# Mask product, normalisations and gate transposes of a gated cross-attention and expert layer

**Profiler page.** The page is one execution under the profiler, slowest core; times in us unless marked ns, Lnnn a source line. Parts: engine busy times, 40 slices in busy tenths (PEclk is TensorE's granted clock), DMA queues, the critical chain, the costliest instruction groups (busy, mean ns, idle before and its releaser), DMA issues.

```text
span 1021.0 us, 28199 instructions
## 1 busy us (share of the span) xinstructions
PE 929.7 (91%) x8690; PEld 694.3 (68%) x8691; DVE 698.6 (68%) x1796; ACT 550.4 (54%) x1575; POOL 629.5 (62%) x665
## 2 busy tenths in 40 slices
PE   6899999999999999999999998189999999999993
PEld 6678877777777777777777776146666666666662
DVE  6669899999999999999999978323333333333331
ACT  3567766666666766766766665034343343434331
POOL 2757667867777776776776774435545555555552
PEclk9899999999999999999999999589999999999997
DMA  6212231321221221321221221013333333333432
GB/s 220 60 34 67 68 79 32 77 69 30 77 68 31 80 65 33 84 58 36 81 58 48 58 59 39 26 34 62 56 51 57 57 58 55 56 58 52 62 53 26
DMA packets 94484, 60.58 MB, mean 59 GB/s; under 512 B 54699, under 2 KB 87171, under 8 KB 94435
## 3 DMA queue, kind: packets, MB, share of 16 engines
q1 hardware_dynamic: 78754, 41.25, 14.9%
q0 software_dynamic: 15680, 18.69, 11.4%
HBM read 36.57 MB, written 18.29 MB: 54 GB/s over the span
## 4 chain that ended last, share of the span: by engine, by line
DMA 28%; PE 24%; issue 17%; DVE 16%; ACT 9%; POOL 3%; SPq 1%; DVEq 1%; ACTq 1%; POOLq 0%
DMA out_dram<-o,pair 26%; PE bank L369 5%; PE bank L371 5%; PE bank L370 5%; ACT e L617 3%; PE bank L423 3%; DVE qp L809 3%; DVE nmx L757 2%; ACT oTh L624 2%; DVE vl L842 2%; PE bank L562 1%; PE bank L413 1%; PE bank L445 1%; PE bank L464 1%; POOL pair_list L1098 1%
## 5 line engine op out<-in xcount | busy, mean ns | idle before, releaser
L617 ACT ACTIVATE e<-bank,nmx 128x77 f32<-128x77 f32 x512 | 124.1, 329 | 145.4 <-DVE nmx L757 145.3
L1111 POOL DMA_INDIRECT out_dram<-o,pair x71 | 112.1, 1579 | 140.0 <-ACT o L708 87.2
L922 DVE TENSOR_TENSOR xTl<-bank,xTh 128x256 bf16<-128x256 f32 x71 | 30.2, 425 | 218.4 <-ACT xTh L692 218.4
L1061 POOL TENSOR_TENSOR qt<-qs,cst 128x256 f32<-128x256 f32 x128 | 97.1, 778 | 56.7 <-DVE tok L915 30.9
L692 ACT ACTIVATE xTh<-bank 128x256 f16<-128x256 f32 x71 | 27.2, 383 | 191.3 <-PE bank L531 191.3
L1073 POOL TENSOR_TENSOR ql<-qp,qh 128x512 bf16<-128x512 f32 x64 | 81.9, 1279 | 67.4 <-ACT qh L642 67.1
L423 PE MATMUL bank<-cst,e 128*77 128x128 f32 x512 | 84.7, 288 | 16.4 <-ACT e L617 16.4
L763 DVE TENSOR_TENSOR pTl<-bank,pTh 77x512 bf16<-77x512 f32 x128 | 86.8, 678 | 15.3 <-ACT pTh L609 15.2
L609 ACT ACTIVATE pTh<-bank 77x512 f16<-77x512 f32 x128 | 77.0, 601 | 36.3 <-PE bank L423 36.1
L1106 POOL DMA_INDIRECT xin<-xn_rows,pair x71 | 69.9, 984 | 38.2 <-issue 20.1
L369 PE MATMUL bank<-kbd,qh 128*128 128x308 f16 x256 | 76.2, 298 | 4.9 <-DMA kbd<-kst 3.6
(11 more groups left out here) (204 smaller groups left out, 3137.6 us busy)
## 6 DMA issues: line engine op xcount, KB each, us to landing
stage<-in_L_ffn_w_kernel_dram SPq DMA_DIRECT2D x32, 256.0 KB
kbd<-kst SPq DMA_DIRECT2D x128, 38.5 KB, 2.2
xin<-in_x_dram SPq DMA_DIRECT2D x16, 256.0 KB
stage<-in_L_ffn_wo_kernel_dram SPq DMA_DIRECT2D x16, 256.0 KB
xres<-in_x_dram SPq DMA_DIRECT2D x16, 256.0 KB
out_dram<-xres SPq DMA_DIRECT2D x16, 256.0 KB, 2.2
xn_rows<-xn SPq DMA_DIRECT2D x16, 256.0 KB, 2.4
cin<-in_ctx_dram SPq DMA_DIRECT2D x16, 77.0 KB
```

The source lines that it names most:

```text
L617: last = nc.scalar.activation(e[:, j % 2, cols], bS[j % 2][:, cols], ACT.Exp, bias=nmx[:, j % 2, h:h + 1])
L1061: Q.tensor_tensor(qt2[:, a, :], qs[:, 1 - a, :], cst[:, col:col + S], ALU.mult).then_inc(s["qt2_done"], 1)
L1111: Q.indirect_dma_start(out, bass.IndirectOffsetOnAxis(pair[:, kk, 0:1], 0), yw[:, kk % 2, :], None, compute_op=ALU.add).then_inc(s["scatte ...
```

**Old kernel.**

| what | value |
|---|---|
| median of the runs | 1021.9 us |
| the profiled execution, its own time | 1023.14 us |
| span of its trace | 1021.0 us |
| TensorE (PE) busy | 929.7 us, 91% |
| VectorE (DVE) busy | 698.6 us, 68% |
| ScalarE (ACT) busy | 550.4 us, 54% |
| GpSimd (POOL) busy | 629.5 us, 62% |
| PE busy in 260 to 340 us | 76.79 of 80 us, granted clock 1.00 |
| PE busy in 340 to 420 us | 75.75 of 80 us, granted clock 1.00 |
| PE busy in 680 to 1021 us (experts) | 319.54 of 341 us, granted clock 0.98 |

**Task.**

```python
x = x + tanh(g_xattn[0]) * xattn(_layernorm(x), ctx, ctx, lens, ...)
x = x + tanh(g_ffn[0]) * ffn(_layernorm(x), ...)

# xattn: q_in, k_in, v_in are layer-normed again with gain and bias
q = rope((q_in @ Wq + bq) as heads); k = rope((k_in @ Wk + bk) as heads); v = (v_in @ Wv + bv) as heads
scores = einsum('bhqd,bhkd->bhqk', q, k) / sqrt(64)
scores = where(arange(77) < length, scores, -inf)
out = softmax(scores) @ v;  return out as rows @ Wo + bo

# ffn
gate_logits = x @ gate_kernel; top 2 of 8; weights = softmax of the two
out = sum over the two of weight * (silu(x @ w0) * (x @ w1)) @ wo2
```

**Modification.** The mask lives in a tile of 128 rows, of which row 0 holds the values and the others zeros; one product with a full 128x128 of ones over all 308 columns opens the accumulation of each unit, ahead of the waits for q and k. Three normalisations go from VectorE, as subtract and multiply, to ScalarE, as multiply and add, with the shift computed by a small VectorE instruction. The transposes of the second normalised rows go from the end of step 6 on bank `bP1` to the middle of step 7 on `bP0`. GpSimd's wait for the routing goes behind its rotation products, and the record stores behind the q remainder. The pairs of rotation products on GpSimd (`qt2`, and `kt2` in the same way) become one instruction each. On ScalarE the second normalisation stands in step 6 ahead of the copy `oTh`, the copy `x2T` in step 7 behind it, the first normalisation at the end of step 0 and, for the first sequence, ahead of the split of the weights; the zeroing of the mask tile stands on GpSimd ahead of the first power.

```diff
-        maskr = sb("maskr", [1, B, SK], bf16)
+        maskr = sb("maskr", [P, B, SK], bf16)
...
-        P0 = {"Q3": 0, "Tx": 1, "Q0": 1, "Q1": 1, "Q2": 1}
-        P1 = {"G": -2, "V1": 0, "Tc": 1, "K0": 1, "R": -2, "V0": 1, "X2": -1, "K1": 1}
+        P0 = {"Q3": 0, "Tx": 1, "Q0": 1, "Q1": 1, "Q2": 1, "X2": -1}
+        P1 = {"G": -2, "V1": 0, "Tc": 1, "K0": 1, "R": -2, "V0": 1, "K1": 1}
...
 def tensor_step(pe, b, j):
                 wait(pe, "exp_done", n - 1)
+                mrow = maskr[:, b, :] if isinstance(b, int) else maskr[:, bass.ds(b, 1), :].squeeze(1)
+                nc.tensor.matmul(dst, ones[:, :], mrow.unsqueeze(1).broadcast_to([P, HG, SK]), start=True, stop=False,
+                                 skip_group_check=True)
                 if t == 0:
                     wait(pe, "q_ready", b * G + g + 1)
                     wait(pe, "k_placed", (b * 2 + g // 2 + 1) * HG * 16)
-                mrow = maskr[0:1, b, :] if isinstance(b, int) else maskr[0:1, bass.ds(b, 1), :].squeeze(1)
                 for a in range(2):
                     last = mm3(pe, dst, qh[:, g, a, cols], ql[:, g, a, cols], kh[:, g // 2, g % 2, a, :], kl[:, g // 2, g % 2, a, :],
-                               a == 0, False, check=False)
-                for h in range(HG):
-                    last = nc.tensor.matmul(dst[:, h * SK:(h + 1) * SK], ones[0:1, :], mrow, start=False, stop=True,
-                                            skip_group_check=True)
+                               False, a == 1, check=False)
...
+            if j == 7 and has(b - 1):
+                wait(pe, "p0_free", turn(P0, "X2", b, -1))
+                wait(pe, "xn2_done", b * T)
+                for t in range(T):
+                    for k in range(KC):
+                        last = nc.tensor.transpose(bP0[:, (t * KC + k) * P:(t * KC + k + 1) * P], xn2[:, t, k * P:(k + 1) * P], ident)
+                last.then_inc(s["p0_full"], 1)
...
             if j == 0 and has(b - 2):
                 wait(pe, "p1_free", turn(P1, "G", b, -2))
+                wait(pe, "p0_free", turn(P0, "X2", b - 1, -1) + 1)
...
-            if j == 6 and has(b - 1):
-                wait(pe, "p1_free", turn(P1, "X2", b, -1))
-                wait(pe, "xn2_done", b * T)
...
-                        last = nc.tensor.transpose(bP1[:, (t * KC + k) * P:(t * KC + k + 1) * P], xn2[:, t, k * P:(k + 1) * P], ident)
-                last.then_inc(s["p1_full"], 1)
...
 def scalar_step(act, b, j):
+            if j == 6 and has(b - 1):
+                wait(act, "ln2_shift", b)
+                wait(act, "xn_out", (b - 1) * 16)
+                if has(b - 2):
+                    wait(act, "p0_full", turn(P0, "X2", b - 1, -1) + 1)
+                for t in range(T):
+                    nc.scalar.activation(xn2[:, t, :], xres[:, t, :], ACT.Identity, bias=nb2[:, t:t + 1],
+                                         scale=rstd2[:, t:t + 1]).then_inc(s["xn2_done"], 1)
...
+            if j == 7 and has(b - 1):
+                wait(act, "p0_full", turn(P0, "X2", b, -1) + 1)
+                nc.scalar.activation(x2T[:, :, :, :].rearrange("p t k q -> p (t k q)"), bP0[:, :], ACT.Copy).then_inc(s["p0_free"], 1)
...
-            if j == 6 and has(b - 1):
-                wait(act, "p1_full", turn(P1, "X2", b, -1) + 1)
-                nc.scalar.activation(x2T[:, :, :, :].rearrange("p t k q -> p (t k q)"), bP1[:, :], ACT.Copy).then_inc(s["p1_free"], 1)
...
+            if j == 0 and has(b + 1):
+                wait(act, "ln1_shift", (b + 2) * 2)
+                for t in range(T):
+                    nc.scalar.activation(xin[:, t, :], xin[:, t, :], ACT.Identity, bias=nb[:, t:t + 1], scale=rstd[:, t:t + 1]).then_inc(s["xn_done"], 1)
+                nc.scalar.activation(cin[0:SK, :], cin[0:SK, :], ACT.Identity, bias=nb[0:SK, 2:3], scale=rstd[0:SK, 2:3]).then_inc(s["xn_done"], 1)
...
 def _(act):
+            scalar_step(act, *NORM0[1])
             act.wait_ge(s["scales_ready"], 1)
...
 def vector_step(dve, b, j):
             if j == 0 and has(b + 1):
-                for t in range(T):
-                    V.tensor_scalar(xin[:, t, :], xin[:, t, :], mv[:, t, 0:1], rstd[:, t:t + 1], ALU.subtract, ALU.mult).then_inc(s["xn_done"], 1)
-                V.tensor_scalar(cin[0:SK, :], cin[0:SK, :], mv[0:SK, 2, 0:1], rstd[0:SK, 2:3], ALU.subtract, ALU.mult).then_inc(s["xn_done"], 1)
+                wait(dve, "xn_done", (b + 1) * 3)
+                V.scalar_tensor_tensor(nb[:, 0:T], mv[:, 0:T, 0], -1.0, rstd[:, 0:T], ALU.mult, ALU.mult).then_inc(s["ln1_shift"], 1)
+                V.scalar_tensor_tensor(nb[0:SK, 2:3], mv[0:SK, 2, 0:1], -1.0, rstd[0:SK, 2:3], ALU.mult, ALU.mult).then_inc(s["ln1_shift"], 1)
...
             if j == 5 and has(b - 1):
-                wait(dve, "xn_out", c * 16)
...
-                for t in range(T):
-                    V.tensor_scalar(xn2[:, t, :], xres[:, t, :], mv2[:, t, 0:1], rstd2[:, t:t + 1], ALU.subtract, ALU.mult).then_inc(s["xn2_done"], 1)
+                wait(dve, "xn2_done", c * T)
+                V.scalar_tensor_tensor(nb2[:, :], mv2[:, :, 0], -1.0, rstd2[:, :], ALU.mult, ALU.mult).then_inc(s["ln2_shift"], 1)
...
 def gpsimd_step(pool, b, j):
-            if j == 7 and has(b - 2):
-                wait(pool, "route2", (b - 1) * NR2)
...
-                for a, col in ((0, C_SINN), (1, C_SIN)):
-                    Q.tensor_tensor(qt2[:, a, :], qs[:, 1 - a, :], cst[:, col:col + S], ALU.mult).then_inc(s["qt2_done"], 1)
+                Q.tensor_tensor(qt2[:, :, :], qs[:, ::-1, :], sines, ALU.mult).then_inc(s["qt2_done"], 1)
...
-            if j == 7 and has(b - 2):
-                store_records((0, 1))
             for g, rel in due(b, j, Q_AT, 3):
                 c = b + rel
+                if j == 7 and has(b - 2):
+                    wait(pool, "route2", (b - 1) * NR2)
                 wait(pool, "q_hi", c * G + g + 1)
                 Q.tensor_tensor(ql[:, g, :, :], qp[:, :, :], qh[:, g, :, :], ALU.subtract).then_inc(s["q_ready"], 1)
+            if j == 7 and has(b - 2):
+                store_records((0, 1))
...
 def _(pool):
             Q.memset(mhalf[:, :], -0.5).then_inc(s["zeroed"], 1)
+            Q.memset(maskr[:, :, :], 0.0).then_inc(s["zeroed"], 1)
```

More of the change, by code:

```diff
@@ L109, in flamingo @@
         xres, xn2 = sb("xres", [P, T, D], f32), sb("xn2", [P, T, D], f32)
+        nb, nb2 = sb("nb", [P, 3], f32), sb("nb2", [P, T], f32)
         st2, mv2 = sb("st2", [P, T, 6], f32), sb("mv2", [P, T, 2], f32)
@@ L142, in flamingo @@
                  "x_in xres_in w_in x1_out xn_out list_filled list_out "
-                 "ln1 ln1_pow xn_done ln2 ln2_pow xn2_done "
+                 "ln1 ln1_pow ln1_shift xn_done ln2 ln2_pow ln2_shift xn2_done "
                  "p0_full p0_free p1_full p1_free xT_hi cT_hi v_hi "
@@ L496, in tensor_step @@
                 q_products(pe, b, rel, g)
-            if j == 6 and has(b - 1):
-                wait(pe, "p1_free", turn(P1, "X2", b, -1))
-                wait(pe, "xn2_done", b * T)
-                for t in range(T):
-                    for k in range(KC):
-                        last = nc.tensor.transpose(bP1[:, (t * KC + k) * P:(t * KC + k + 1) * P], xn2[:, t, k * P:(k + 1) * P], ident)
-                last.then_inc(s["p1_full"], 1)
         def tensor_tile(pe, it, k):
@@ L583, in _ @@
             pe.wait_ge(s["mask_ready"], 1)
-            pe.wait_ge(s["zeroed"], 7)
+            pe.wait_ge(s["zeroed"], 8)
             pe.wait_ge(s["const_ready"], 2)
@@ L667, in scalar_step @@
                 wait(act, "kt1_done", c * 2 + half)
-                wait(act, "kt2_done", (c * 2 + half) * 2)
+                wait(act, "kt2_done", c * 2 + half)
                 for i in range(4):
@@ L677, in scalar_step @@
                 wait(act, "qt1_done", c * G + g)
-                wait(act, "qt2_done", (c * G + g) * 2)
+                wait(act, "qt2_done", c * G + g)
                 for a in range(2):
@@ L806, in vector_step @@
                 wait(dve, "qt1_done", c * G + g + 1)
-                wait(dve, "qt2_done", (c * G + g + 1) * 2)
+                wait(dve, "qt2_done", c * G + g + 1)
                 wait(dve, "q_ready", c * G + g)
@@ L829, in vector_step @@
                 wait(dve, "ln2_pow", b)
-                wait(dve, "xn_out", c * 16)
-                if has(b - 2):
-                    wait(dve, "p1_full", turn(P1, "X2", b, -2) + 1)
-                for t in range(T):
-                    V.tensor_scalar(xn2[:, t, :], xres[:, t, :], mv2[:, t, 0:1], rstd2[:, t:t + 1], ALU.subtract, ALU.mult).then_inc(s["xn2_done"], 1)
+                wait(dve, "xn2_done", c * T)
+                V.scalar_tensor_tensor(nb2[:, :], mv2[:, :, 0], -1.0, rstd2[:, :], ALU.mult, ALU.mult).then_inc(s["ln2_shift"], 1)
             for _, rel in due(b, j, (X_AT,)):
@@ L974, in _ @@
             dve.wait_ge(s["const_ready"], 2)
-            V.tensor_tensor(maskr[:, :, :], cst[0:1, C_K:C_K + SK].unsqueeze(1).broadcast_to([1, B, SK]),
```

(25 more changed lines are left out.)

**Predicted.** The prediction took TensorE to bound the attention stage, with VectorE close behind. 1021.9 - 27 (mask) - 3 (bank) + 1 (start) = 993, and 2 us for growing waits gave 995 us, 983 to 1009 in 8 cases of 10.

**Effect.** The kernel now needs 1.8% more time.

The changed kernel takes 1040.57 us (median of 4 runs, 1037.26 to 1042.58) against 1021.6 us before (median of 4): a ratio of 1.018 with a 95% interval of 1.0158 to 1.0202. It is 19 us slower.

The account below looks back on a forecast made before the run.

Parts of the forecast that it names:

- the mask: Attention units: one mask product of 308 columns for four saves 0.21 us a unit, 27 us over 128 units.
- the bank: Gate transposes leave the second bank: their 2.1 us wait goes, the context transposes' 5.6 us may shrink; 3 us counted.
- the start: Kernel start: pays about 1 us for the memset and ScalarE's normalisation ahead of the weight split.
- growing waits: Allowance for waits that grow: 2 us taken back, from 993 to 995 us.
- TensorE sets the pace: Attention stage, some 540 us: TensorE, busy 76.79 of 80 us, sets the time; what leaves its queue leaves the time.
- GpSimd loses its wait ahead of the rotation. None of this is on TensorE's path.: GpSimd in attention: its wait ahead of the rotation goes; by itself this is not on TensorE's path.
- VectorE loses some 2 us a sequence: Normalisations: VectorE loses some 2 us a sequence of about 37; ScalarE gains five instructions of about 0.45 us.
- The rival: ScalarE waits in order for VectorE and GpSimd's power; exponentials 2 us later, 32 us lost, 1027 us; chance of slower 0.06.

**Why the prediction was wrong.**

The forecast was 995 us, from 1021.9 less 27 for the mask and 3 for the bank, plus 1 at the start and 2 for growing waits. Measured were 1040.6 us. Two steps failed: the step that TensorE sets the pace took away the gain, and the step that GpSimd's new order lies on nobody's path is the main cause of the loss. With GpSimd's old order put back and everything else kept, the changed kernel took 1024.4 us, a ratio to before of 1.0006 (0.9992 to 1.0021) against 1.018.

**"TensorE sets the pace."** This step failed first, and it took the whole gain with it. It was read from TensorE's 76.79 busy us in 80, with VectorE named as close behind. Over 100 to 580 us TensorE was busy for 95% and VectorE for 93%; both shares count work, and neither says who ends last. With the mask product alone changed, the kernel took 1023.6 us against 1023.9 on the same chip. TensorE's busy time fell by 19.4 us in 480, VectorE's stayed at 447 us, and TensorE's waits for the exponentials and for `vl`, which VectorE writes, grew by 16.4 us; the prediction had put 2 us for waits that grow. Of the chain of work that ended last, TensorE's split products made up 20.5% before and 8.7% then. The exponentials themselves hang on VectorE: over the same 480 us ScalarE waited 129.1 us for VectorE's maximum in the kernel before.

**The size of the mask saving.** The term was right as far as TensorE's queue goes: 0.20 us a unit, and no gap came back at the head of the unit. The weight load of 128 rows took 97 ns and that of one row 94. That agrees with the Trainium skill, page "TensorE: Matmul & The Clock Gate", section "LDWEIGHTS (loading the stationary operand)", by which the load time goes with the columns and not with the rows.

**"GpSimd loses its wait ahead of the rotation. None of this is on TensorE's path."** This step failed second, and it is the main cause of the slowdown. GpSimd's wait for the routing went behind the rotation products of q, and two stores of routing records went behind the remainder of q (the low part that is left of the rotated q). The move did two things to VectorE, which had 2.6 us to spare in 37.7. It let the rotation run while VectorE wrote the routing records, and a conversion of four columns took 1246 ns instead of 162. And it set the two record stores, 2.3 us, between the q remainder and the powers that VectorE needs (the reciprocal square roots of the variances); in one sequence VectorE stood for 0.93 us, then ScalarE for 0.87, then TensorE for 1.14. Before, the stores lay in time in which GpSimd waited for q anyway, and the computation of the variances met the q remainder instead (1204 ns, now 176). Undoing either half alone gave 1027.6 us (ratio 1.0026), with only the wait back ahead of the rotation, and 1026.1 us (ratio 1.0006), with only the stores back ahead of the q remainder. So neither stall alone costs more than a few us, and both together cost 1.2 us a sequence. That one stall alone is free because it replaces the collision that was there before is a reading of the durations; no run has none of the three.

**"VectorE loses some 2 us a sequence" to ScalarE.** The size was about right: VectorE is busy for 33.5 us a sequence and was for 35.1. It bought nothing. With GpSimd's order restored, VectorE's busy time over 480 us is 22.3 us less than before (424.94 against 447.28), and its listed waits, all for copies by ScalarE, are 22.4 us more: 23.3 us for `oTh` (12.5 before), 15.4 for `pTh` (5.9), 5.4 for `vh` (none listed) and 0.5 for `xTh` (3.8). In the changed kernel, returning the first normalisation to VectorE cut its wait for `pTh` from 13.4 to 4.5 us and returning the second cut that for `oTh` from 23.1 to 10.5, and the times were 1044.3 and 1042.1 us: what VectorE no longer computes, it waits for. That the same exchange explains why the kernel with the old order is no faster than before is read from its trace; no run took the normalisations back there.

**The rival.** The way to slower that was named, ScalarE waiting inside its stream for the power and delaying the exponentials, 1027 us, had the right neighbourhood and the wrong agent. The two runs that took one of ScalarE's normalisations back did not gain; the power was late because of GpSimd's queue.

**The bank and the start.** The two waits that the bank was to relieve, of the gate transposes (1.9 us in 480) and of the context transposes (5.6), are gone from the changed kernel's list. But TensorE now waits 13.0 us for `cin` and 9.0 for `oTl`, and no run changed the bank alone, so what it is worth stays open. The start cost 0.4 us, not 1: the first copy of the context stands at 24.46 us and stood at 24.09, for the zeroing (1.13 us) lay in time in which GpSimd waited for the first variances.

**What to carry to other kernels.**

Where two engines are above 90%, work taken off one need not shorten anything. Their own waits need not tell them apart either: here, before the change, TensorE's in the steady part were 23.8 us and VectorE's 22.2. Follow the chain of work that ends last, and take the work off one engine alone before crediting it: 19.4 us less of TensorE's gave a ratio of 0.999. Moving a wait down a queue also moves what stands behind it; list every later instruction of that queue, who waits for each and what other engine's short work it will now run beside. An idle stretch that a long instruction of no urgency fills is worth keeping, and a stall may show up only when a second one joins it, so undo the halves one by one.

**What the runs showed of the hardware.**

A tiny VectorE instruction can take more than a microsecond if it meets a GpSimd one. The conversion of 4 columns took 163 ns alone and 1246 beside the rotation, and in the changed kernel it ended 0.03 us after the rotation did (301.22 and 301.19 us). With GpSimd's order restored, the variances `vv` started 0.07 us after the q remainder and ended 0.04 us after it (301.36 and 301.32); in the kernel before they started 0.06 us ahead of it (299.95 and 300.01) and still ended 0.04 us after it (301.22 and 301.18). An instruction that reads one of its inputs from PSUM was not held up: `pTl` took 0.68 us beside GpSimd's `kst` (296.15 to 296.92) as it did without. The Trainium skill, page "SBUF — State Buffer", section "SBUF: two separate sides", says that GpSimd shares a port pair with those VectorE instructions that run in a two-port mode or have two inputs in SBUF, and that this pair is "an exclusive lock, not a bandwidth split": whichever starts first has it for the whole instruction. The common ends agree with a lock. The recorded starts of the kernel before do not show who took it first, and no trace here shows whether the conversion and `vv` ran in a two-port mode.

GpSimd's rotation as one instruction of 512 columns took 1.26 to 1.28 us undisturbed, and 1.41 as two of 256: 0.14 us less, with more of the time in one piece for VectorE to run into.
